# Twelve output units and two rows of the second norm placed beside the last attention head

### What is the reference?

```python
# per sequence, x: [2048, 2048], 16 heads of 128
q, k, v = (layernorm(x) @ W.T for W in (Wq, Wk, Wv))      # by head
scores  = clip(q @ k.T / sqrt(128), -1024, 1024) + alibi_and_causal_mask
z       = softmax(scores) @ v
x       = x + z @ Wo.T                                    # units "b"
n       = layernorm(x)                                    # second norm
gates   = softmax of the two largest of n @ gate_w.T + gate_b, placed at their experts
x       = x + n @ W.T + b + sum_e gates[e] * (n @ A[e].T) @ B[e].T   # units "c"
```

### What does the change do?

- `BFILL` goes from 8 to 12: the last head's filler is 12 output units, 11 of them spread from slot 9 on, and the twelfth as 8 matmuls in each of the two slots behind the last span.
- The store, the norm (in quarters, `norm_quarter`) and the transpose of rows 0 and 1 of the second norm move into the last head's slots (`ROW_SCALE`, `ROW_NORM`, `ROW_TURN`).
- The last head's q and k weights are loaded into the place of `wv`, as soon as the last v group is through.
- In the first norm, VectorE copies the transposed row and evicts a group ahead of the statistics of a later row; the first v, q and k weights wait for other rows of x; ScalarE does one Exp on a constant while it waits for the first statistics.
- The feed-forward bias comes in four quarters with a semaphore each: the first behind the first chunk of x2, the others behind the fourth.
- The conversion of `wo` and `wf` to bf16 in DRAM is issued 4 times a head instead of 5.

```diff
@@ -32,7 +32,7 @@
 VS = 130
 LAG = 2
 ZR = 3
-BFILL = 8
+BFILL = 12
 NB = 64
@@ -144,13 +144,18 @@
     cost = []
     for (kind, _, _) in GROUPS[h]:
         cost += [1 if kind == "v" else 2] * NDC
-    first = 10 if h == NH - 1 else 0
+
+    first = 9 if h == NH - 1 else 0
     n, total, cuts, done, k = len(SPANS[h]), sum(cost), [], 0, 0
+    if h == NH - 1:
+        total -= 2 * NDC
     for j in range(n):
         while k < len(cost) and done < total * max(0, j + 1 - first) / (n - first):
             done += cost[k]
             k += 1
         cuts.append(k)
+    if h == NH - 1:
+        cuts += [len(cost) - NDC // 2, len(cost)]
     return cuts
@@ -185,9 +190,23 @@
         Z_DONE[_n + LAG] = (_h, _c2 // 4)
 B_DONE = {}
-for _n in range(BFILL):
+for _n in range(BFILL - 1):
     B_DONE[SPAN0[NH - 1] + next(k for k in range(len(CUTS[NH - 1]))
                                 if CUTS[NH - 1][k] >= NDC * (_n + 1)) + 1] = _n
+
+_row = {_n // 4: _t for _t, _n in B_DONE.items() if _n % 4 == 3}
+ROW_SCALE = {_row[_i]: _i for _i in range(2)}
+ROW_NORM = {_row[_i] + 1 + _k: (_i, _k) for _i in range(2) for _k in range(4)}
+ROW_TURN = {_row[_i] + 7: _i for _i in range(2)}
+assert max(ROW_NORM) < NSP and max(ROW_TURN) < NSP + LAG
+
+
+def slot_groups(t):
+
+    h = ALL[min(t, NSP - 1)][0]
+    k = t - SPAN0[h]
+    m0 = 0 if k == 0 else CUTS[h][k - 1]
+    return h, m0, CUTS[h][k]
 class Sems:
@@ -371,17 +390,16 @@
                     load_residual(s, b)
             if t in B_DONE:
                 load_residual(s, B_DONE[t] + 4)
-        for b in range(12, NB):
+            if t in ROW_TURN:
+                second_transpose(s, ROW_TURN[t])
+        for b in range(BFILL + 3, NB):
             load_residual(s, b)
-            if b == 12 or b % 4 == 1:
+            if b % 4 == 1:
                 second_transpose(s, (b - 9) // 4)
         for c in range(NB):
             i, og = c_unit(c)
             if c == 0:
                 e.wait_ge(S["pp_mm"], unit_b(s, NB))
-                for q in range(4):
-                    e.dma_start(B["fbx"][:, q * 512:(q + 1) * 512],
-                                D_["fb"].ap()[:, q * 512:(q + 1) * 512]).then_inc(S["fbx"], 16)
             if c == 32:
                 e.wait_ge(S["pp_mm"], unit_c(s, 16))
                 e.dma_start(B["fbz"][:, :], D_["fb"].ap()).then_inc(S["fbz"], 16)
@@ -392,6 +410,9 @@
             e.wait_ge(S[f"x2s{i % 2}"], 16 * (8 * s + i // 2 + 1))
             e.dma_start(c_chunk(B, c), D_["x2"].ap()[s][i][:, og * 512:(og + 1) * 512]
                         ).then_inc(S[f"cc{c % 8}"], 16)
+            for q in {0: (0,), 3: (1, 2, 3)}.get(c, ()):
+                e.dma_start(B["fbx"][:, q * 512:(q + 1) * 512],
+                            D_["fb"].ap()[:, q * 512:(q + 1) * 512]).then_inc(S[f"fbx{q}"], 16)
             if c == 3:
                 second_transpose(s, 14)
                 second_transpose(s, 15)
@@ -419,7 +440,7 @@
 def load_first_weights(e, B, D_, S, early=False):
     e.dma_start(B["wv"][:, :], D_["wv"].ap()[0].rearrange("p c o -> p (c o)")).then_inc(S["wv"], 16)
     if early:
-        e.wait_ge(S["xl2"], 16)
+        e.wait_ge(S["xl0"], 32)
     for w in ("wq", "wk"):
         e.dma_start(B[w][:, :], D_[w].ap()[0].rearrange("p c o -> p (c o)")).then_inc(S[w], 16)
@@ -429,8 +450,8 @@
     i, og = c_unit(c)
     fb = B["fbx" if c < 48 else "fbz"]
     e.wait_ge(S[f"cc{c % 8}"], 16 * (8 * s + c // 8 + 1))
-    if c == 0:
-        e.wait_ge(S["fbx"], 64 * (s + 1))
+    if c < 16 and c % 4 == 0:
+        e.wait_ge(S[f"fbx{og}"], 16 * (s + 1))
     if c == 48:
         e.wait_ge(S["fbz"], 16 * (s + 1))
     e.tensor_tensor(c_chunk(B, c), c_chunk(B, c), fb[:, og * 512:(og + 1) * 512],
@@ -448,7 +469,7 @@
     e.dma_start(B["idb"][:, :], D_["idf"].ap()).then_inc(S["cstb"], 16)
     for k in range(2):
         e.memset(ones_columns(B, k), 1.0).then_inc(S["ones"], 1)
-    e.wait_ge(S["xl0"], 16)
+    e.wait_ge(S["xl1"], 16)
     load_first_weights(e, B, D_, S, early=True)
     e.wait_ge(S["ap"], 16)
     e.dma_start(B["lag"][:, :], D_["lag"].ap()).then_inc(S["lag"], 16)
@@ -497,7 +518,13 @@
                 e.memset(ones_columns(B, k), 1.0).then_inc(S["ones"], 1)
     e.wait_ge(S["wv"], 16 * (NH // 2) * NSEQ)
     for w in ("wq", "wk"):
-        e.wait_ge(S[w], 16 * NH * NSEQ)
+        e.wait_ge(S[w], 16 * (NH - 1) * NSEQ)
+        e.wait_ge(S[w + "l"], 16 * NSEQ)
+
+
+def last_weights(B, w):
+
+    return B["wv"][:, 0:NDC * DH] if w == "wq" else B["wv"][:, NDC * DH:2 * NDC * DH]
 def attn_pool(e, s, fill, B, D_, S):
@@ -519,8 +546,8 @@
                                 [[1, 128]], ALU.is_ge, fill, base=0,
                                 channel_multiplier=-1).then_inc(S["mask"], 1)
-            if s == 0 and h >= 8 and k % 7 == 2 and k < 35 and 5 * (h - 8) + k // 7 < 32:
-                n = 5 * (h - 8) + k // 7
+            if s == 0 and h >= 8 and k % 10 == 2:
+                n = 4 * (h - 8) + k // 10
                 w, q, part = ("wo", "wf")[n // 16], n // 4 % 4, n % 4
                 e.dma_start(D_[w + "b"].ap()[q][:, part * 2048:(part + 1) * 2048],
                             D_[w].ap()[q][:, part * 2048:(part + 1) * 2048]).then_inc(S[w + "b"], 16)
@@ -531,7 +558,12 @@
                     e.wait_ge(S["pp_mm"], done + GROUP0[h] + n + 1)
                     e.dma_start(B["wv"][:, :],
                                 D_["wv"].ap()[x + 1].rearrange("p c o -> p (c o)")).then_inc(S["wv"], 16)
-                if kind in ("q", "k") and y == 3 and x + 1 < NH:
+                if kind == "v" and y == NT - 1 and x + 1 == NH // 2:
+                    e.wait_ge(S["pp_mm"], done + GROUP0[h] + n + 1)
+                    for w in ("wq", "wk"):
+                        e.dma_start(last_weights(B, w), D_[w].ap()[NH - 1].rearrange("p c o -> p (c o)")
+                                    ).then_inc(S[w + "l"], 16)
+                if kind in ("q", "k") and y == 3 and x + 1 < NH - 1:
                     e.wait_ge(S["pp_mm"], done + GROUP0[h] + n + 1)
                     e.dma_start(B["w" + kind][:, :],
                                 D_["w" + kind].ap()[x + 1].rearrange("p c o -> p (c o)")
@@ -568,6 +600,17 @@
                  bias=mv[:, 5:6]).then_inc(S["ap"], 1)
+def norm_quarter(e, n, k, src, dst, B, S):
+
+    mv = B["mv"][n % 2]
+    if k == 0:
+        e.wait_ge(S["nmr"], n + 1)
+    x = e.activation(dst[:, k * 512:(k + 1) * 512], src[:, k * 512:(k + 1) * 512],
+                     AF.Identity, scale=mv[:, 3:4], bias=mv[:, 5:6])
+    if k == 3:
+        x.then_inc(S["ap"], 1)
+
+
 def next_norm(e, sp, B, S):
     if sp in NX_RSTD:
@@ -575,17 +618,12 @@
     if sp in NX_NORM:
         j, k = NX_NORM[sp]
         n = ln_first(1, j)
-        mv = B["mv"][n % 2]
         if k == 0:
-            e.wait_ge(S["nmr"], n + 1)
             if j < 2:
                 e.wait_ge(S["tp_mm"], 4 * NT)
             else:
                 e.wait_ge(S[f"xt{j % 2}"], 16 * (j // 2))
-        x = e.activation(B[f"na{j % 2}"][:, k * 512:(k + 1) * 512], B[f"xq{j % 2}"][:, k * 512:(k + 1) * 512],
-                         AF.Identity, scale=mv[:, 3:4], bias=mv[:, 5:6])
-        if k == 3:
-            x.then_inc(S["ap"], 1)
+        norm_quarter(e, n, k, B[f"xq{j % 2}"], B[f"na{j % 2}"], B, S)
 def gate_exp(e, s, g, B, S):
@@ -596,6 +634,9 @@
 def scalar_program(e, B, D_, S):
     e.wait_ge(S["cst"], 32)
+
+    e.activation(B["gt"][:, 176:177], B["cst"][:, CST_EPS:CST_EPS + 1], AF.Exp).then_inc(S["warm"], 1)
+    e.wait_ge(S["warm"], 1)
     for i in range(NT):
         if i >= 4:
             e.wait_ge(S["tp_mm"], 4 * (i - 3))
@@ -611,13 +652,20 @@
             x.then_inc(S["exp"], 1)
             if s == 0:
                 next_norm(e, sp, B, S)
-        for i in range(NT):
+            if sp in ROW_SCALE:
+                i = ROW_SCALE[sp]
+                e.wait_ge(S["pp_ev"], unit_b(s, 4 * i + 3) + 1)
+                e.dma_start(D_["x2"].ap()[s][i], B[f"x2r{i}"][:, :]).then_inc(S[f"x2s{i}"], 16)
+                norm_scale(e, ln_second(s, i), B, S)
+            if sp in ROW_NORM:
+                i, n = ROW_NORM[sp]
+                norm_quarter(e, ln_second(s, i), n, B[f"x2r{i}"], B[f"xm{i}"], B, S)
+        for i in range(2, NT):
             if i in (5, 9, 13):
                 gate_exp(e, s, i // 4 - 1, B, S)
             e.wait_ge(S["pp_ev"], unit_b(s, 4 * i + 3) + 1)
             e.dma_start(D_["x2"].ap()[s][i], B[f"x2r{i % 2}"][:, :]).then_inc(S[f"x2s{i % 2}"], 16)
-            if i >= 2:
-                e.wait_ge(S[f"mt{i % 2}"], 16 * (8 * s + i // 2))
+            e.wait_ge(S[f"mt{i % 2}"], 16 * (8 * s + i // 2))
             norm(e, ln_second(s, i), B[f"x2r{i % 2}"], B[f"xm{i % 2}"], B, S)
         for c in range(NB):
             if c == 7:
@@ -789,15 +837,22 @@
     first_stats(1)
     n = 0
     for i in range(NT + 1):
-        if i + 2 < NT:
-            first_stats(i + 2)
         for g in range(4 if i < NT else 0):
```

(36 more changed lines are left out.)

### What did one profiled run look like?

How to read it: one execution, slowest core, us unless ns; L and a number is a source line. 1 busy time by engine, 2 the same in 40 slices (tenths; PEclk the granted TensorE clock), 3 DMA queues, 4 the chain that set the end, 5 groups by cost and what they waited for, 6 DMA issues and landing times.

```text
span 2863.2 us, 56926 instructions; the slowest of 8 cores (2837.0 to 2863.2 us)
## 1 busy us (share of the span) xinstructions
PE 2729.3 (95%) x17752; PEld 1588.9 (55%) x18020; DVE 1535.5 (54%) x3560; ACT 1030.0 (36%) x2129; POOL 418.1 (15%) x844
## 2 busy tenths in 40 slices
PE   5899999999999899989999999999999988998999
PEld 4556666666664444434456666666666544444444
DVE  6566677766666644421124556666666664443211
ACT  4366665544444412200003554444444452121000
POOL 0011110111112100043311111001110120002332
PEclk9999999999999999999999999999999999999999
DMA  8446666655656487687632222222221257877653
GB/s 228 94 100 123 128 129 134 108 82 72 98 77 133 112 206 204 162 230 217 174 106 51 44 43 39 40 40 40 42 38 25 40 153 132 212 202 199 173 155 123
DMA packets 266528, 336.82 MB, mean 118 GB/s; under 512 B 180480, under 2 KB 180608, under 8 KB 255744
## 3 DMA queue, kind: packets, MB, share of 16 engines
q1 hardware_dynamic: 214976, 155.35, 24.9%
q0 software_dynamic: 28224, 110.70, 20.6%
q10 hardware_dynamic: 23040, 67.12, 6.3%
HBM read 284.41 MB, written 92.27 MB: 132 GB/s over the span
## 4 chain that ended last, share of the span: by engine, by line
PE 85%; DVE 5%; DMA 5%; issue 3%; SPq 1%; ACT 1%; POOL 1%; DVEq 0%; another core or an unknown queue 0%; ACTq 0%; POOLq 0%
PE pp L950 29%; PE pp L946 15%; PE pp L891 14%; PE pp L873 12%; PE pz L1004 7%; PE ps L1017 5%; PE pp L897 1%; PE pz L912 1%; DMA zTt<-xm1t 1%; DMA wvt<-wv 1%; DMA xb1t<-x 1%; DVE bs1t L637 1%; SPq L339 1%; DMA zTt<-xm0t 1%; DMA cx5t<-x2d 0%
## 5 line engine op out<-in xcount | busy, mean ns | idle before, releaser
L946 PE MATMUL pp<-wvt,xnTt 128*128 128x256 bf16 x4096 | 513.0, 275 | 13.9 <-DMA wvt<-wv 10.1
L950 PE MATMUL pp<-xnTt,wqt 128*128 128x512 bf16 x2048 | 516.4, 379 | 8.0 <-DMA wqt<-wq 5.7
L950 PE MATMUL pp<-xnTt,wkt 128*128 128x512 bf16 x2048 | 516.4, 379 | 3.1
L891 PE MATMUL pp<-wft,zTt 128*128 128x512 bf16 x2010 | 467.1, 384 | 21.3 <-DVE cx0t L686 14.1
L873 PE MATMUL pp<-wot,zTt 128*128 128x512 bf16 x1996 | 456.9, 381 | 10.7 <-DVE x2r1t L675 4.5
L946 PEld LDWEIGHTS pp<-wvt,xnTt 128*128 128x128 bf16 x4096 | 400.1, 99 | 78.8 <-issue 11.8
L891 PEld LDWEIGHTS pp<-wft,zTt 128*128 128x128 bf16 x2048 | 201.6, 99 | 265.2 <-issue 31.1
L873 PEld LDWEIGHTS pp<-wot,zTt 128*128 128x128 bf16 x2048 | 198.7, 98 | 236.2 <-issue 15.5
L950 PEld LDWEIGHTS pp<-xnTt,wqt 128*128 128x128 bf16 x2048 | 198.8, 98 | 186.8 <-issue 6.3
L950 PEld LDWEIGHTS pp<-xnTt,wkt 128*128 128x128 bf16 x2048 | 198.6, 98 | 183.7
L833 DVE TENSOR_SCALAR sp1t<-ps 128x512 f32<-128x512 f32 (+3 forms) x384 | 220.9, 575 | 108.3 <-PE ps L1017 81.8
(11 more groups left out here) (199 smaller groups left out, 2966.1 us busy)
## 6 DMA issues: line engine op xcount, KB each, us to landing
wvt<-wv POOLq DMA_DIRECT2D x16, 1024.0 KB, 10.0
wqt<-wq POOLq DMA_DIRECT2D x32, 512.0 KB, 5.9
wkt<-wk POOLq DMA_DIRECT2D x32, 512.0 KB, 6.3
wot<-wobd POOLq DMA_DIRECT2D x32, 512.0 KB, 7.9
x2d<-x2r0t ACTq DMA_DIRECT2D x16, 1024.0 KB, 6.1
x2d<-x2r1t ACTq DMA_DIRECT2D x16, 1024.0 KB, 7.0
wft<-wfbd POOLq DMA_DIRECT2D x32, 512.0 KB, 8.7
xq0t<-x SPq DMA_DIRECT2D x8, 1024.0 KB, 7.4
```

The lines of the kernel that those rows point to most:

```text
L891: e.matmul(pp[:, :], B["zT"][:, z:z + 128], B["wf"][:, og * 8192 + dc * 512:og * 8192 + (dc + 1) * 512], start=(dc == 0), stop=False)
L946: r = e.matmul(pp[:, 0:256], B["xnT"][:, o:o + 128], B["wv"][:, dc * 256:(dc + 1) * 256], start=(dc == 0), stop=(dc == NDC - 1))
L950: r = e.matmul(pp[:, :], B["w" + kind][:, dc * DH:(dc + 1) * DH], tokens, start=(dc == 0), stop=(dc == NDC - 1))
```

### How fast was the old version?

| what | value |
|---|---|
| time, median of 3 runs | 2853.25 us (2847.69 to 2857.54) |
| the profiled execution: its time, and the span of its slowest core | 2864.74 us, 2863.2 us |
| TensorE matmul busy | 2729.3 us, 95% of the span |
| VectorE busy | 1535.5 us, 54% |
| ScalarE busy | 1030.0 us, 36% |
| GpSimd busy | 418.1 us, 15% |
| chain that ended last, share of TensorE | 85% |
| mean granted TensorE clock, by core | 0.986 to 0.990 |

### Did it help?

Slower: a run takes 0.51% more time than it did.

The changed kernel is slower: the ratio to the kernel before is 1.0051, with a 95% interval of 1.0031 to 1.007. Forecast were 2820 us; the six executions that the ratio uses took 2864.18 to 2880.3 us, beside 2847.69 to 2857.54 us before. (Executions in which the cores of one die ran at a visibly lower clock are left out of every ratio and every median here.)

The account below looks back on a forecast made before the run. TensorE was taken to bound the kernel, matmuls busy for 95% of the span. Gains of 17.4 + 7 + 5.7 + 3 (filler) + 5 + 4 = 42 us, less some 9 for collisions, gave 33 us: 2820 us, range 2804 to 2840.

Parts of the forecast that it names:

- the wait at the eighth chunk (cx7): First feed-forward units: this wait, then 5.5 us, should grow, as transposes of rows 14 and 15 come no sooner.
- 5 us of gain: First feed-forward units: what the prediction kept of 14.1 us of waits, after allowing for a longer wait at cx7.
- The first step: First feed-forward units: the quartered bias should take most of 14.1 us of waits.
- The forecast 4 us: First norm: copies ahead of statistics cut the 16.9 us for xnT, v's weights start a row later; 4 us kept.
- The largest term: Behind each attention: gate waits of rows 0 and 1 go, 17.4 us, and most lost clock, about 7 us.
- the prediction's counter-argument: Behind the attention: the gate wait moves to row 2, part of the case for 2866 us.
- The waits for the last head's q weights: Last head: its weights, loaded a head earlier, end the two waits for wq, 5.7 us.
- collisions in the last head: Last head: a third more filler meets row stores, transposes and residual loads; some 9 us deducted.
- strongest way to the other side: Whole kernel: held-up exps and z transposes, gate wait at row 2, later v weights; 2866 us. Slower by over 0.3%: 0.05.
- later v weights: Start of the kernel: in the case for 2866 us, v's weights starting later cost 6 us.

### Why was the prediction wrong?

The main cause of the slowdown is the one line of the change that the prediction put at nothing, without a reason: the conversion of the feed-forward and output weights to bf16 was spread from 5 pieces a head to 4, so that its last pieces ran among the loads of wo at the end of the first sequence's attention. The transpose of the last head's first z rows, which the first output unit needs, took 24.8 us to land instead of 4.2 on the profiled cores, and TensorE stood 10.4 to 22.5 us on every core (before: 1.4 us at most). With the rhythm alone put into the kernel before, that kernel was slower by 0.7% (ratio 1.007, 1.0022 to 1.0117); with the rhythm alone taken out of the changed kernel, the wait fell to at most 2.0 us, and the attention of the first sequence from 898.6 to 885.0 us.

It is the larger of two causes by the stage that it lengthens, 13.6 us against 6.7 us for the second one below. By the time of the whole kernel the two can't be ranked: the ratio to the kernel before was 0.9972 (0.9932 to 1.0012) with the rhythm alone taken out (the first sequence's feed-forward then grew by 8.0 us), and 0.9991 (0.996 to 1.0022) with the loading of the bias alone put back. Either one removes the slowdown.

The Trainium skill, "DMA: Bandwidth & Descriptors", section "Queues, rings and completion order", says that a DMA engine takes turns between the queues it has work for, a packet at a time. The trace agrees in kind: the transpose is issued on time, on SyncE's queue, and is late by what GpSimd's queue moves beside it, whose loads of wo landed after 23.5 us by the median instead of 7.9. No run here shows the turns themselves.

The second cause is the feed-forward bias in quarters. The prediction had the quarters take most of 14.1 us of waits at the first feed-forward units, had the wait at the eighth chunk (cx7) grow in return, and kept 5 us of gain. The first step held: the wait for the first chunk's eviction (cx0) fell from 11.9 to 15.7 us a core to 1.0 to 4.4 us. The second named the wrong place: the wait at cx7 was 1.5 to 7.4 us a core before and 0.6 to 4.7 us after. The limit is the transpose of row 14 of the second norm. The prediction said that it would come no sooner; it came later, by the medians 22.6 us behind the start of the feed-forward in both sequences, where it had been 16.4 and 15.6 us. TensorE met it at that row's gate product, which it reached 8 us sooner, and waited 13.8 to 37.0 us a core in the two sequences, where before it had not waited at all. So the 5 us of gain are the step that failed here: the feed-forward lost 4.0 and 2.7 us by the median of the cores, and with the loading of the bias alone put back it took 248.4 and 249.5 us again, as before the change. Here is the transpose on the profiled core of the kernel before and of the kernel after, each from the view of its tile at the start of the first sequence's feed-forward:

```profile
L339 SPq DMA_TRANSPOSE zTt<-xm0t x1: 8744/8744/8744, 1217.1 to 1217.1; - x1
...
DMA to landing us min/median/max: 10.9/10.9/10.9
```

```profile
L358 SPq DMA_TRANSPOSE zTt<-xm0t x1: 9207/9207/9207, 1225.0 to 1225.0; - x1
...
  PE pz L967: 18.5, 1
...
DMA to landing us min/median/max: 23.0/23.0/23.0
```

Twice the landing time has two parts. GpSimd's adds were through sooner, relative to the transpose, and so was its load of the third quarter of wf: 7.5 us behind the transpose's issue instead of 11.8 us (1232.55 and 1228.89 us in the timelines). With that load held until the transposes had landed, the worst waits went (18.8 us a core at most instead of 37.0), the feed-forward took 249.6 and 248.4 us, and the ratio of the whole kernel to the kernel before was 0.9966 (0.9927 to 1.0006). But 14.8 us of wait at least remained, which took back what TensorE had gained at the first units. About half of that is TensorE's earlier arrival. The other half is the transpose itself, which still took 12.9 to 17.5 us to land over the cores and sequences, instead of 8.2 to 13.0; with the bias loaded as before it took 7.4 to 11.9. Whether the bias quarters ahead of it in its queue hold it up, or the first results, which are now stored beside it, stays open.

The first norm gave nothing. The forecast 4 us came from TensorE's 16.9 us of waits for VectorE's copies, less something for v's weights, which start a row later. The waits for the copies are gone, but waits for ScalarE's normed rows and for v's weights took their place. Up to the first score TensorE waited some 39 us in all (26.9 + 7.0 + 3.3 + 1.9) instead of 36 (17.6 + 16.9 + 1.5), each on the profiled core; here are its waits in the first 120 us, before and after:

```profile
core 4 of [0, 1, 2, 3, 4, 5, 6, 7], span 2863.2 us
...
PE ps L963 <- ACT xn0t L567: 17.6, 1, 17.6
PE ps L963 <- DVE xnTt L796: 16.9, 11, 3.3
PE pp L946 <- DMA wvt<-wv: 1.5, 1, 1.5
```

```profile
core 5 of [0, 1, 2, 3, 4, 5, 6, 7], span 2874.0 us
...
PE ps L1023 <- ACT xn0t L599: 26.9, 4, 16.2
PE pp L1004 <- DMA wvt<-wv: 7.0, 1, 7.0
PE ps L1023 <- ACT xn3t L599: 3.3, 1, 3.3
PE ps L1023 <- ACT xn1t L599: 1.9, 1, 1.9
```

It is so on every core: 36.8 to 39.0 us of waits where the kernel before had 33.6 to 36.8. That ScalarE is late because VectorE now takes its statistics behind the copies is likely from the order of the program, but no run shows it alone. Between 40 and 100 us the granted clock was 0.91 instead of 0.98 to 1.00, and the first score came at 117.6 instead of 116.7 us by the median of the cores.

The largest term was wrong in size, and its mechanism is shown in part. The prediction counted 17.4 us for the gate waits of rows 0 and 1 behind the attention, 5.7 and 11.7 us on the profiled core, and about 7 us for the clock that they cost. They did vanish in the changed kernel: the other output units took 196.3 us, to within 0.1 us, on every core and in both sequences, and the stretch's granted clock rose from 0.84 and 0.83 to 1.00. But those waits were not the kernel's, only that core's. By core, the kernel before had 5.5, 0.2, 0.8, 8.7, 17.4, 0, 1.1 and 2.8 us of them, so that the waits of this term were 2 us on the median core, and 17.4 us on one core only. The time is that of the slowest core, and another core can be the slowest by another wait: removing it on one of them bounds the gain by the distance to the next. Nor is it shown that moving the rows is what removed them in the first sequence. With the new rhythm alone in the kernel before, no core waited there either, though rows 0 and 1 were still normed behind the attention; and with rhythm and bias both put back in the changed kernel, three cores waited 1.0 to 6.2 us at row 2, where the prediction's counter-argument had the gate wait go. In the second sequence, where no conversion runs, two cores waited 2.4 and 11.7 us before and none after. The waits for the last head's q weights were on all cores (4.4 to 6.2 us), and they are gone, as forecast with 5.7 us.

The prediction took 9 us off for collisions in the last head. No sign of them is left once rhythm and bias are put back. Then the attention with its four more units plus the other output units was 11.1 us shorter than before in the first sequence and 4.5 us in the second, and the kernel ran at a ratio of 0.9947 (0.9905 to 0.9988). The forecast 2820 us would have been 0.988, so that about half of the gain was missing even then.

The prediction's strongest way to the other side came to 2866 us, near the six executions' 2864.18 to 2880.3 us, but that is luck. It had the exps and z transposes held up by some 12 us in each sequence by the new waits in the order of ScalarE and SyncE; the transpose was held up in the first sequence alone, and issued on time. Its later v weights were right: that wait grew from 1.5 to 7.0 us on the profiled core.

What stays open besides: with the rhythm alone put back, the feed-forward of the first sequence grew from 252.5 to 260.5 us. The cores then reached it within 6.4 us of each other (1198.1 to 1204.5 us) instead of 13.7 (1204.3 to 1218.0 us), so that more of their transfers would fall together; but with the bias put back too they came as close (1195.8 to 1205.0 us) and took 248.6 us. So the nearness alone does not do it, and whether the cores disturb each other was not tried.

### What carries over to other kernels?

A background transfer is priced by what it lands among, not by its bytes: spreading the same 32 pieces a little wider put their tail beside a transpose that TensorE was waiting for and cost about as much (ratio 1.007 alone) as all the rest of the change but the bias gained (0.9947). Before a wait is counted as gain, look at it on all cores, and ask which other input the engine needs next, for an earlier arrival only meets that one, and whether what is moved lands beside it. A change that bundles several edits needs a price for each, also for the one that looks like a detail.

### What was not expected of the hardware?

A DMA transpose of one 128x512 tile landed 4.2 us behind its issue beside the loads of wo alone, and 24.8 us with conversions in between. While TensorE stood, its granted clock fell to the lower of its two levels (0.50, 1.2 of 2.4 GHz): in the changed kernel it was 0.50 in the mean over 20 us of the wait for that transpose, and 0.56 over nearly all the wait for row 14 in the first sequence. Here are the two stretches:

```profile
945.00:965.00 20.00, 0.00 (x0) 0.00 (x0) 0.00 (x0) 0.00 (x1) 0.29 (x1) 0.50 0.82 167
...
1230.00:1248.00 18.00, 0.00 (x0) 0.00 (x0) 0.86 (x2) 0.00 (x0) 4.55 (x6) 0.56 1.16 167
```

In both the DMA engines' share is high (0.82 and 1.16), and they moved 167 GB/s: while the transposes were late, other transfers were going on.
